# Four of seventeen token tiles through all four experts, the rest sorted in parts of seven and six

## The diff under test

Tiles 0 and 1 (early) and 15 and 16 (late) are not sorted: each passes all four experts, so 16 dense blocks are added, eight ahead of the sorted ones in the numbering and eight behind. The sorted parts are tiles 2 to 8 and 9 to 14, of 17 and 15 blocks: 32 in place of 40, and 48 blocks in all in place of 40. The four dense blocks of a tile share one turned copy of its rows, taken from x2s in SBUF. Early outputs wait in SBUF (ysd) for their weights; late ones are weighted and summed by VectorE as they leave PSUM. Dense tiles have no scatter into or out of HBM and no gather. The unused matmuls go, but for three ahead of step yT 0 and three ahead of out 0. Each engine's order is now a written list of letters in place of the sorted table of times.

```diff
-    PARTS = [range(0, 8), range(8, NT)]
+    EARLY, LATEST = range(0, 2), range(15, NT)
+    PARTS = [range(2, 9), range(9, 15)]
...
+        BLK = ([("early", t, e) for t in EARLY for e in range(E)] + [("sorted", k) for k in range(NK)]
+               + [("late", t, e) for t in LATEST for e in range(E)])
...
+        turn_bank = lambda i: 3 if BLK[i][0] == "early" else 3 + i % 2
+        second_bank = lambda i: (4, 6, 5 + i % 2, 5 + i % 2)[stage_of(i)]
...
-        RG = [range(0, 4), range(4, 8), range(8, 12), range(12, NT)]
+        RG = [range(0, 4), range(4, 9), range(9, 13), range(13, NT)]
...
+        STEPS = {
+            "pe": (
+                "yyooyyooyyooyxyoolxybolxybolxylxxlorxlyxlolxxylcbocrdybobcdxlgdycblobdcbydcxgoaxlycdlodcrbadxaba"
...
+            "dve": (
+                "wwwoopwuoqopsuoqopusaoqopsaouqsoplvuoqrsbbeoeplvbueorqbdstdeboepzbudqebodejbsdopuaeqdlovdsrbaepa"
...
         def order(who):
 
-            steps = []
...
-            return sorted(steps, key=lambda s: place_of(who, *s))
+            left = {kind: instances(who, kind) for kind in NAMES[who].values()}
+            return [(NAMES[who][step], next(left[NAMES[who][step]])) for step in STEPS[who]]
...
-            FILLS = {("yT", 13): 2, ("out", 13): 3, ("x2T", 10): 7, ("yT", 14): 7, ("lgm", 11): 2, ("yT", 15): 2}
...
-                    if two(i):
-                        fill(bank[3], 2)
...
-                    if two(ts[0]):
-                        fill(bank[3], 3)
...
                 elif kind == "b1":
-                    if i == 0:
-                        pe.wait_ge(sem("slot"), PART0_GROUPS)
-                        fill(bank[3], 8)
...
+                    else:
+                        pe.wait_ge(sem("x2"), BLK[i][1] + 1)
+                        source = x2s[:, BLK[i][1], 0:D]
+                    pe.wait_ge(sem("bT"), rows_of(i))
...
                 elif kind == "b4":
                     dve.wait_ge(sem("w2_mm"), i + 1)
...
+                    elif BLK[i][0] == "early":
+                        _, t, e = BLK[i]
+                        dve.tensor_copy(ysd[:, t, e, :], ps).then_inc(sem("yo"), 1)
...
+                            dve.tensor_scalar(acc[:, t % DEEP, :], ps, weight, None, ALU.mult).then_inc(sem("yo"), 1)
+                        else:
+                            dve.wait_ge(sem("yo"), i)
+                            dve.scalar_tensor_tensor(acc[:, t % DEEP, :], ps, weight, acc[:, t % DEEP, :], ALU.mult,
+                                                     ALU.add).then_inc(sem("yo"), 1)
```

More of the change, by code:

```diff
@@ L310, in build_kernel, with before_in @@
         two = lambda i: i < PARTS[1].start
+        TOKENS = [range(0, PARTS[1].start), range(PARTS[1].start, NT)]
+        dense_of = lambda t: t if t < len(EARLY) else len(EARLY) + t - LATEST.start
+        BLK = ([("early", t, e) for t in EARLY for e in range(E)] + [("sorted", k) for k in range(NK)]
+               + [("late", t, e) for t in LATEST for e in range(E)])
+        sort_of = lambda i: BLK[i][1]
+        block_of = lambda k: len(EARLY) * E + k
+        new_rows = lambda i: BLK[i][0] == "sorted" or BLK[i][2] == 0
+        rows_of = lambda i: sum(1 for n in range(i + 1) if new_rows(n)) - 1
+        turned_rows = lambda i: sum(1 for n in range(i + 1) if new_rows(n) and BLK[n][0] != "early")
+        last_user = lambda r: max(n for n in range(len(BLK)) if rows_of(n) == r)
+        stage_of = lambda i: 0 if BLK[i][0] == "early" else 3 if BLK[i][0] == "late" else 1 + block_part(sort_of(i))
+        STAGE0 = [next((n for n in range(len(BLK)) if stage_of(n) == g), 0) for g in range(4)]
+        turn_bank = lambda i: 3 if BLK[i][0] == "early" else 3 + i % 2
+        second_bank = lambda i: (4, 6, 5 + i % 2, 5 + i % 2)[stage_of(i)]
+        def before_in(bank_of, i):
+            return max((n for n in range(i) if bank_of(n) == bank_of(i)), default=-1)
+        sorted_tiles = lambda g: range(max(RG[g].start, PARTS[0].start), min(RG[g].stop, PARTS[1].stop))
         aside = lambda i: i > PARTS[1].start and i % 2
         out_bank = lambda i: 5 + i % 2 if two(i) else 5
-        second_bank = lambda k: 5 + k % 2 if block_part(k) else 6
         RANK0 = D + 5 * E
         TOTAL0 = RANK0 + 5 * E
-        RG = [range(0, 4), range(4, 8), range(8, 12), range(12, NT)]
+        RG = [range(0, 4), range(4, 9), range(9, 13), range(13, NT)]
         group_of = lambda i: next(g for g, ts in enumerate(RG) if i in ts)
@@ L321, in build_kernel @@
         router_bank = lambda g: bank[0] if g < PART0_GROUPS and g % 2 else bank[7]
[L323 to L326, removed]
         BY_TILE = ["h0in", "yT", "xb", "h0b", "out", "x2T", "lgm", "gat", "fin"]
@@ L345, in place_of @@
[L345 to L365, removed]
@@ L367, in order @@
-        def order(who):
-            steps = []
-            for kind in AT[who]:
-                count = NK if kind in BLOCKWISE else NT if kind in BY_TILE + ["scat"] else len(RG) if kind in BY_GROUP else E if kind == "w1s" else 2 if kind in BY_PART else len(FB)
-                steps += [(kind, i) for i in range(count) if kind != "regs" or (i - FIRST[block_part(i)]) % 8 == 0]
-            return sorted(steps, key=lambda s: place_of(who, *s))
+        NAMES = {
+            "pe": dict(y="yT", o="out", x="x2T", l="lgm", r="rank", g="regs", a="b1", b="b2", c="b3", d="b4"),
+            "act": dict(h="xb", y="yT", x="x2T", p="ln1a", q="h1a", s="x2", k="c1w", m="c1s", n="c2", t="wts", w="w1s", a="b1", b="b2", e="rs", c="b3"),
+            "pool": dict(h="h0b", s="scat", f="h1b", n="c2", t="table", a="b1", d="b4"),
+            "sp": dict(h="h0in", l="load", g="gat", f="fin"),
+            "dve": dict(o="out", p="ln1a", u="ln1b", q="h1a", s="x2", k="c1", n="c2", l="lg", v="sel", r="rank", t="table", z="rel", j="wts", w="w1s", a="b1", b="b2", e="rs", d="b4"),
+        }
@@ new lines, in build_kernel @@
+        STEPS = {
+            "pe": (
+                "yyooyyooyyooyxyoolxybolxybolxylxxlorxlyxlolxxylcbocrdybobcdxlgdycblobdcbydcxgoaxlycdlodcrbadxaba"
+                "cbdglaxcbxladcbacdxbldablacbcadbcradcbdacbgdgadcbabcdabacdcbdacbcabdcabadcbdabdcabdccabdcdababcd"
+                "adcbadcbdadcbcabddcacbabdabcadcbdcdabcbddcbcbdbcbcddcbdcbdcdcdd"
+            ),
+            "act": (
+                "nwyywhwhwhhypynqnypyhhsynyqpahxnshxyqphhayxsqxpyxhxsxyhqxsbxbeyephcbxeycqshbhcbexyepcbtehbceyqsx"
+                "cphaxybceqcsabapeacxbkbexacaebeqcxbmsacebaxeabcaebceabcectbacbeeacabebaceacbecbaecabecabceabebac"
+                "ecbaeabcecbeacakbcembkaebccakbaemeccbabeeamcabebcaebccaecbaebcbeeccbebekbckmecbekmcbcbenekcmckmn"
+                "nnm"
+            ),
+            "pool": (
+                "nhhhhfhhnfhhhhhfsshshhsssfnshfhtaanfshaaafanssdadaaasddfdsadaaadfdadsadtadaddaaaddaddaddaaddadda"
+                "adddadadadadddnnnn"
+            ),
+            "sp": (
+                "hhhhhhhhhhhhhhhhllhllllllllllllllllllllllfllggglglgfgllflgffflfgfggggffgfffffff"
+            ),
+            "dve": (
+                "wwwoopwuoqopsuoqopusaoqopsaouqsoplvuoqrsbbeoeplvbueorqbdstdeboepzbudqebodejbsdopuaeqdlovdsrbaepa"
+                "duabbekadebeqdasbdenabedabalevbezdabradetbdbeadeabadbeeadjbadebeadbaebadedabebdebadaebdebaeddabk"
+                "aebnadebkeddabaedkdnbbeaeadbebaedabnddebaedbdbededbaebebdekbkdednbdebnedkdkndndkn"
+            ),
+        }
@@ new lines, in there, with instances @@
+        def there(who, kind, i):
+            if kind in ("load", "regs") or (who == "pool" and kind in ("b1", "b4")):
+                return BLK[i][0] == "sorted" and (kind != "regs" or (sort_of(i) - FIRST[block_part(sort_of(i))]) % 8 == 0)
+            if kind == "b1":
+                return new_rows(i) and (who != "pe" or BLK[i][0] != "early")
+            if kind in ("scat", "gat"):
+                return PARTS[0].start <= i < PARTS[1].stop
+            return True
+        def instances(who, kind):
+            count = len(BLK) if kind in BLOCKWISE else NT if kind in BY_TILE + ["scat"] else len(RG) if kind in BY_GROUP else E if kind == "w1s" else 2 if kind in BY_PART else len(FB)
+            return iter([i for i in range(count) if there(who, kind, i)])
@@ L416, in c_read, with gathered @@
             return who, sum(c_reader(k) == who for k in range(q + 1))
+        def gathered(t):
+            return [k for k in range(PARTS[0].start, PARTS[1].stop) if k % DEEP == t % DEEP]
         def store(eng, i):
@@ L472, in turned, with rows_bank @@
             ins_.then_inc(sem(f"c_read_{who}"), 1)
+        def rows_bank(i):
+            return router_bank(group_of(BLK[i][1])) if BLK[i][0] == "early" else bank[0]
         def spread(a, w):
@@ L710, in _ @@
                 elif kind == "b1":
[L711 to L718, removed]
+                    m = sort_of(i)
+                    pool.wait_ge(sem(f"xg_in{m % 4}"), 16 * (m // 4 + 1))
+                    if m >= 8:
+                        pool.wait_ge(sem(f"y_stored{m % 2}"), 16 * (m // 2 - 3))
```

(90 more changed lines are left out.)

115 lines of the change are left out of this document (65 added, 50 removed).

## The computation

```python
h = jnp.concatenate([h, _L0_txt_ref(x_txt, L0_txt_weights)], axis=1)
h = h + _L0_attn_ref(_layernorm(h, axis=-1), ...)
h = h + _L0_ffn_ref(_layernorm(h, axis=-1), ...)

# _L0_ffn_ref; E = 4 experts, D = 256, H = 512
h_norm = layer_norm(h, rn_g, rn_b)
g = jax.nn.softmax(jnp.einsum('bsd,ed->bse', h_norm, router_w), axis=-1)
top2_w, top2_idx = jax.lax.top_k(g, 2)
top2_w = top2_w / (jnp.sum(top2_w, axis=-1, keepdims=True) + EPS_GATE)
hid = jnp.einsum('bsd,edh->bseh', h, w1)
hid = jax.nn.relu(layer_norm(hid, ln_g, ln_b))
expert_out = jnp.einsum('bseh,ehd->bsed', hid, w2)
top2_out = jnp.take_along_axis(expert_out, idx, axis=-2)
out = jnp.sum(top2_out * top2_w[..., None], axis=-2)
return layer_norm(out, on_g, on_b)
```

## The kernel as it stood

| | before |
|---|---|
| time, median of 3 runs | 492.49 us (491.58 to 493.1) |
| the profiled execution's own time | 492.58 us |
| its span | 490.8 us |
| busy: PE, DVE, ACT, POOL | 431.7, 334.1, 295.2, 156.3 us |
| the unused matmuls (L932) | 59, 18.14 us busy |
| granted TensorE clock, share of full speed | 0.957 |
| VectorE in one expert block: statistics (L1655), eviction (L1670) | 0.693 us, 0.422 us |
| indirect scatters into the sorted buffer | 34, 0.987 us each on POOL |

### One profiled run, no edit

How to read it: one execution, slowest core, us unless ns; L and a number is a source line. 1 busy time by engine, 2 the same in 40 slices (tenths; PEclk the granted TensorE clock), 3 DMA queues, 4 the chain that set the end, 5 groups by cost and what they waited for, 6 DMA issues and landing times.

```text
span 490.8 us, 9987 instructions
## 1 busy us (share of the span) xinstructions
PE 431.7 (88%) x3149; PEld 363.0 (74%) x3149; DVE 334.1 (68%) x981; ACT 295.2 (60%) x667; POOL 156.3 (32%) x261
## 2 busy tenths in 40 slices
PE   7879999799899999999989789999999999999400
PEld 5769977567688878787877667888878888888300
DVE  6886576688999325335887877857665666565584
ACT  2854468277966465226654455876786777877351
POOL 6000000000000000002253887764778644553322
PEclk9999999799999999989989999999999999999855
DMA  8982099700039742964411322222322333252252
GB/s 177 190 230 58 33 320 325 230 0 2 1 77 256 183 115 67 240 212 140 140 45 54 100 83 68 98 87 67 109 98 77 109 108 110 75 148 79 94 198 83
DMA packets 58734, 59.94 MB, mean 122 GB/s; under 512 B 25368, under 2 KB 51260, under 8 KB 57404
## 3 DMA queue, kind: packets, MB, share of 16 engines
q1 hardware_dynamic: 54236, 48.68, 37.0%
q0 software_dynamic: 3552, 9.74, 5.3%
q10 hardware_dynamic: 896, 0.89, 0.7%
HBM read 34.50 MB, written 24.80 MB: 121 GB/s over the span
## 4 chain that ended last, share of the span: by engine, by line
PE 57%; DVE 12%; issue 10%; POOL 8%; ACT 8%; DMA 3%; SPq 1%; POOLq 0%; DVEq 0%; ACTq 0%
PE bank L1047 12%; PE bank L884 9%; PE bank L434 8%; PE bank L436 7%; PE bank L435 7%; POOL sorted_x L674 3%; PE bank L1033 3%; PE bank L904 3%; PE bank L958 2%; POOL h L709 1%; DMA expert_y<-ysb,toid 1%; PE bank L1015 1%; DMA got<-expert_y 1%; ACT U L471 1%; DVE spj L1408 1%
## 5 line engine op out<-in xcount | busy, mean ns | idle before, releaser
L1047 PE MATMUL bank<-w,hr 128*128 x320 | 75.8, 380 | 1.1 <-DVE ysb L1670 0.6
L1047 PEld LDWEIGHTS bank<-w,hr 128*128 128x128 f32 x320 | 60.1, 190 | 11.1 <-issue 2.1
L647 POOL MEMSET ones<- 128x128 f32 x1 | 0.2, 209 | 204.9 <-PE bank L919 204.9
L1241 ACT ACTIVATE hr<-bank,gsel 128x128 f32<-128x128 f32 x160 | 59.9, 461 | 0.0
L722 POOL DMA_INDIRECT expert_y<-ysb,toid x40 | 42.8, 1070 | 50.6 <-DVE ysb L1670 30.6
L884 PE MATMUL bank<-Tb,U 68*32 68x68 f32 x1024 | 45.4, 354 | 0.3 <-issue 0.3
L884 PEld LDWEIGHTS bank<-Tb,U 68*32 68x32 f32 x1024 | 40.1, 140 | 3.6 <-issue 3.0
L1655 DVE BATCH_NORM_STATS2 bsth<-bank 128x6 f32<-128x512 f32 x40 | 27.7, 693 | 20.1 <-PE bank L436 19.8
L674 POOL DMA_INDIRECT sorted_x<-x2s,slot x34 | 33.6, 987 | 14.9 <-issue 9.7
L1233 ACT ACTIVATE hn<-bank,nmrh,rsh 128x512 f32<-128x512 f32 x40 | 31.1, 778 | 11.5 <-DVE nmrh L1664 9.9
L434 PE MATMUL bank<-w_hi,bT_hi 128*128 x80 | 35.0, 438 | 0.2 <-issue 0.2
(11 more groups left out here) (304 smaller groups left out, 1169.6 us busy)
## 6 DMA issues: line engine op xcount, KB each, us to landing
Tb<-ssm_kernels SPq DMA_DIRECT2D x16, 680.0 KB, 7.3
sorted_x<-zpad SPq DMA_DIRECT2D x6, 1419.0 KB, 13.3
xg<-sorted_x SPq DMA_DIRECT2D x40, 129.0 KB, 2.1
got<-expert_y SPq DMA_DIRECT2D x17, 256.0 KB, 4.3
XI<-in_x_dram SPq DMA_DIRECT2D x12, 288.0 KB, 5.6
h0r<-h_spill SPq DMA_DIRECT2D x17, 128.0 KB, 2.1
out_dram<-acc SPq DMA_DIRECT2D x17, 128.0 KB
w1raw<-in_L_ffn_w_dram SPq DMA_DIRECT2D x4, 512.0 KB, 15.9
```

Of the source, the lines that this page charges most:

```text
L1047: mm = pe.matmul(bank[second_bank(i)][:, 0:D], hr[:, i % 3, c, :], w2[:, bass.ds(expert[i], 1), c, :].rearrange("p o n -> p (o n)"), start ...
L1241: last = act.activation(hr[:, i % 3, c, :], bank[3 + i % 2][:, c * P:(c + 1) * P], ACT.Relu, scale=gsel[:, i, 0, c:c + 1], bias=gsel[:, i, ...
```

## A guess before measuring

Tile preparation, not TensorE, bounds the kernel before the first sorted block; TensorE bounds it afterwards, then a 30 us tail. Span 490.8 + 5 - 2.5 - 20 + 2.5 = 475.8 us, time 477.5 us, range 470 to 486.

## Timing with the edit

The edit saved 0.92% of the run time.

The changed kernel takes 489.17 us, the median of 20 runs (485.59 to 491.6), against 492.78 us before; the ratio is 0.9908 with a 95% interval of 0.9884 to 0.9932. It is faster by 0.9%, where 3% was forecast. The profiled execution took 486.02 us, with a span of 484.3 us; a second profile, of the same kernel run again, has a span of 487.0 us and stands nearer to the median.

A forecast was written before the change was run, and what follows sets the result against it.

The forecast's parts named there:

- the sorted part's start: Start of the first sorted block, after tiles are normalized, routed and scattered: forecast 5 us later.
- VectorE's added work: Ahead of the first sorted block: early blocks add about 14 us to VectorE's 60 of 77 us busy.
- one more tile in the first part: Ahead of the first sorted block: the first part now also needs tile 8; counted within the 5 us later start.
- in TensorE time that held fills and waits: Ahead of the sorted blocks: eight dense blocks run in TensorE time previously spent on unused matmuls and waiting.
- the tail: From the last matmul to the span's end: 30 us falls to 10 to 11, 20 less, as late blocks cover scatter and gather.
- The step between: Behind the first sorted block's start: still 40 blocks, 2.5 us less for turns, 2 to 3 us more for sums.
- six turns of rows: In the eight late dense blocks: six need no turn of their rows, at 0.42 us each, about 2.5 us less.
- sums beside the late blocks: Near the end: six tiles' sums share VectorE with the late blocks, costing 2 to 3 us.
- The way to slower: Before the sorted part: early blocks delay VectorE's tile chain, start slips 25 us to 325, total 497 us; slower at all 0.08.

## Afterwards

### Why the prediction was half right

The prediction had the direction, and its size was wrong: 3% against 0.9%, a time outside its range. In what follows the first sorted product is the moment when TensorE first multiplies a sorted block's rows by w1.

The main cause of the measured outcome is that the first sorted product came 14.0 us later in the first profile and 16.3 us later in a second one (299.49, then 313.45 and 315.82), which took back most of the 21.8 us that the end of the kernel gained (30.4 us from the last matmul to the span's end, then 8.65). Of the 14.0 and 16.3 us, 1.0 and 0.6 lie ahead of the tiles' projections and vary from one execution to the next. From the first tile's turn to the first sorted product it was 74.4 us and is 87.3 and 90.1.

**The step that failed** was the sorted part's start, forecast 5 us later, for VectorE's added work and one more tile in the first part. The sorted rows did come about that much later: their first load is issued 5.3 us later, at 298.2 in place of 292.9. But from that issue to the first sorted product it was 6.6 us and is 15.3, and in that time TensorE is busy with tiles' projections and early blocks, which stand ahead in its order. The prediction put the eight early blocks "in TensorE time that held fills and waits" and never set the two amounts side by side: by an estimate from the timelines they take 27 us of TensorE ahead of the first sorted product, the unused matmuls that went gave 12.2 us, and of 7.85 us of waits only 2.5 were used. With one more tile's work, 3 us, that is 15 us.

This sum says what stood ahead, not that TensorE's work alone set the start. Why the waits weren't used, the trial runs show in part. VectorE got 15.4 us more work ahead of the first sorted product, where 14 were forecast, and each engine goes through a fixed list. With two of the early blocks' three passes through w1 left out, 7.5 us of TensorE's work, the front was no shorter (88.2 us) and the time was 488.3 us, against 488.9 for the changed kernel beside it: TensorE's waits were 10.0 us against 6.5, and its clock was lower. With 4.7 us less of VectorE's work the time was 485.9 us, and the front was 1.1 to 3.9 us shorter; by the medians VectorE's work weighs more, but with four runs each this isn't shown. One clear place of the coupling is VectorE's table of the sorted blocks' experts. TensorE's step that loads these experts into registers waited for it, and the early block's product behind that load waited 2.65 us; with the table later it waited 6.06 us and the time was 491.8; with the load later too, TensorE waited 3.14 us for the next VectorE step behind the table, and the time was 489.1. How the 14 us divide between TensorE's own work, its waits for VectorE and the order of the list isn't settled. With the table moved and both cuts together the time was 491.0 us, but with 5.38 us of wait behind the register load; both cuts with that load out of the way were not tried. Without any early block, with tiles 15 and 16 dense at the end, no unused matmuls and the rest of the changed kernel's order, the front was still 82.9 us long, with 21.1 us of waits and a clock of 0.88.

**The step that held** was the tail. Forecast were 20 us less, measured were 21.8. The late blocks do cover the last scatter and gather, and from the last matmul to the end it is 8.65 us, where 10 to 11 were forecast. The forecast took over 7.5 us from the last pass of VectorE to the end; it is 5.9 us now.

**The step between**, 40 blocks before and 40 after, was forecast unchanged on balance (2.5 us less for six turns of rows, 2.5 more for sums beside the late blocks) and measured 1.3 and 1.7 us more. The six turns were put too high: one took 0.42 us by its row, but TensorE's next matmul starts 0.21 us after it (296.80, then 297.01), as matmuls overlap. What the sums cost no run shows.

**The way to slower** that the prediction named, the start slipping by 25 us because VectorE's chain is held up, went in that direction and about half as far (14.0 us); how much of that is VectorE's chain is open, as said.

What the early dense blocks and the late ones are worth by themselves is only bounded. Tiles 15 and 16 dense at the end and no early blocks, on the front of the kernel before, took 492.1 us, no gain at all: it has 44 blocks behind the first sorted product in place of 40, which cost 16.7 us there, nearly the 18 us that the end gave back. With tiles 0 to 8 in its first part and no unused matmuls, on the order of the changed kernel, it took 505.1 us. In both the order of the last steps is not the changed kernel's.

### What to carry to other kernels

Unused matmuls and waits are not one pool of free time: before new work goes there, add up what it needs on TensorE and set it against the unused matmuls that go, and count a wait as usable only if the engine that is waited for has room too. When a dense piece takes a sorted piece's place, count the pieces on each side of the point where the critical engine's steady stretch starts. Before a trial run is called later or earlier by one profile, look whether it was later already ahead of the edit. Where a wait is put down to one engine and unused work placed right at it lands behind it, look for a step without busy time in between, such as a register load.

### What the runs showed of the hardware

The changed kernel waited 2.65 us on TensorE in one profile and 2.62 us in another at the same place; from 285 to 295 us the granted clock was 1.00 in the first and 0.83 in the second, and the eight matmuls behind the wait took 1.97 and 2.87 us. The Trainium skill's "TensorE: Matmul & The Clock Gate", section "What's actually happening", says that the array's clock has two levels, 2.4 GHz when it was busy and 1.2 when it was idle; the trace agrees on the lower level: in the run with eight unused matmuls put at that wait, they came behind 3.06 us of wait, took 3.42 us where eight took 2.10 in the kernel before, and the granted clock from 285.6 to 288.8 us was 0.50, which is the level of 1.2 GHz. With 7.5 us of the early blocks' matmuls left out, the clock from 285 to 295 us was 0.66 in the one profile; whether the missing work is the reason isn't shown, as the unedited kernel's two profiles differ at this place too.

A register load on TensorE took 0.31 to 1.07 us in the changed kernel; the one that stands ahead of the waiting product took 0.82 us (0.78 in the run with the table later), and that product started 0.4 us after its end. The profile put the 2.65 us of wait down to a VectorE eviction; moving the table and the load showed that it was the load's.
